# Retention attention on one core: the loop over pairs of images written out on every engine, with waits on constants

## The chip, the cores and the metric

The kernel runs on one core of a Trainium2 chip. The metric is the device time in microseconds (us), from the median of several executions. A core has five engines that run their own instruction streams side by side and meet only over semaphores: TensorE (PE, with its weight loads listed as PEld), VectorE (DVE), ScalarE (ACT), GpSimd (POOL) and SyncE (SP), which here only issues transfers.

## The reference, cut to what matters

A small image model: tokens are made of 64 images (196 tokens of 192 features each), then comes an attention block without a softmax, then a mixture of 8 experts. The change is in the attention block, of which this is the core:

```python
def _L0_attn_ref(x, Wq, Wk, Wv, Wg, Wo, gn_weight, gn_bias):
    B, T, _ = x.shape                                   # 64, 196, 192
    Q = _xpos((x @ Wq).reshape(B, T, H, DQK), 1.0)      # H = 6 heads, DQK = 128
    K = _xpos((x @ Wk).reshape(B, T, H, DQK), -1.0)     # a rotation by position
    V = (x @ Wv).reshape(B, T, H, DV)                   # DV = 64
    scores = jnp.einsum('bihd,bjhd->bhij', Q, K) * DQK ** (-0.5)
    scores = scores * _decay_mask(T)[None]              # causal decay in place of softmax
    out = jnp.einsum('bhij,bjhv->bihv', scores, V)
    concat = out.reshape(B, T, H * DV)
    g = concat.transpose(0, 2, 1).reshape(B, H, DV, T)
    mean = jnp.mean(g, axis=(2, 3), keepdims=True)
    var = jnp.var(g, axis=(2, 3), keepdims=True)
    g = (g - mean) / jnp.sqrt(var + 1e-05)              # a norm over each head
    g = g.reshape(B, H * DV, T) * gn_weight[None, :, None] + gn_bias[None, :, None]
    return g.transpose(0, 2, 1) * jax.nn.silu(x @ Wg) @ Wo
```

Its result is added to the tokens, these are normalized, routed to one of the experts by a softmax over 8 logits, and go through that expert.

## The kernel before

The program has three stages one after the other, each with a block of five instruction streams: `tokenize`, `attend` and `experts`. Only `attend` is touched. It treats the 64 images as 32 pairs (`PAIRS`); the two images of a pair lie side by side in the free dimension of most tiles.

The work on a pair is a pipeline over four pairs. While pair p is projected to queries, keys, values and gates (`project`, `values`, `gates` on TensorE) and its first scores are made, pair p - 1 gets its last scores and outputs, its group norm and its gate, pair p - 2 its output projection and residual, and pair p - 3 its routing and its dispatch to the experts' rows. In the function `pair(r, par)` of each engine the names `now`, `gated`, `added` and `routed` say which of the four are there; `p = r * 2 + par`.

In one pair TensorE runs six projections of a head pair's queries or keys (L668 and L676 are the two halves of a product with 192 rows of contraction, 128 and 64), two products for the values and two for the gates by the same lines, the scores (L738), the outputs (L752), the projection of pair p - 2 (L772) and some small matmuls. For each of the six projections ScalarE copies the PSUM bank with its halves exchanged (L865), VectorE multiplies the bank by the cosines (`straighten`, L1041), GpSimd multiplies the copy by the sines (L955) and adds the two (L963). The banks are few, so that TensorE waits for `straighten` before it may write a bank again: the third `project` waits for the first `straighten`, and the second `values` for the fourth. VectorE further applies the decay mask to the scores (`decay`, L1051), takes statistics (L1068, L1139, L1142), adds the residual (L1133), and does the small arithmetic of the norms and the routing. Dependent steps of this arithmetic are chained by `Chain.link`: each step adds one to a semaphore of VectorE's own and the next waits for its count.

The order of the work on each engine is written out by hand in `pair`. The pairs 0 to 3 are written out in the program; a hardware loop (`Fori`) from round 2 to 15 then runs the pairs 4 to 31, two in a round; and three more calls of `pair` let the pipeline run empty. SP's stream, which loads the tokens and residuals of each pair, has a loop from round 1 to 14. Since `r` is a register in the loops, the wait values, such as `p * 6 + (n + 1)`, are worked out by register instructions, and so are those of the chain:

```python
    def enter(self, i, per):
        self.per, self.base = per, self.n
        self.off = i * per + self.base
        self.n = 0
```

`chain.enter(r - 2, PER_ROUND)` makes each later count `off + n`, with `off` in a register; a round has 60 links. The heads of the loops stand at L850 (TensorE), L942 (ScalarE), L1007 (GpSimd), L1259 (VectorE) and L646 (SP).

Of the kernel before, what the change touches and what calls it, by code (L numbers as in the profile page):

```python
# [30 lines left out]
PAIRS = B // 2  # L31
# [124 lines left out]
def later(r):  # L156

    return not isinstance(r, int) or r > 0
# [344 lines left out]
def attend(nc, a, h_dram, z_dram, xT, prob, count, groups):  # L503
    with ExitStack() as ctx:
# [90 lines left out]
        def live(q):  # L595

            return not isinstance(q, int) or 0 <= q < PAIRS
# [13 lines left out]
        @block.sync  # L611
        def _(sp):
            def load_x(p, par):
                sp.dma_start(x[:, par], xT[:, :, bass.ds(p * 2, 2)]).then_inc(x_in[par], 16)

            def load_residual(p, par):
                for t, rows in enumerate(CHUNKS):
                    sp.dma_start(hres[0:rows.stop - rows.start, par, t::2, E:],
                                 h_dram[rows, bass.ds(p * 2, 2)]).then_inc(res_in[par], 16)

            def next_residual(p, par):

                sp.wait_ge(res_added, p * 2 - 2)
                load_residual(p, par)

            def load_flat(t, name, signal):
                dims = " ".join("abcd"[:len(t.shape) - 1])
                src = a[name]
                if len(t.shape) > 2:
                    sizes = dict(zip("abcd", t.shape[1:]))  # L630
                    src = src.rearrange(f"p ({dims}) -> p {dims}", **sizes)
                sp.dma_start(t[:], src).then_inc(signal, 16)

            load_x(0, 0)
            for t, name in qk_loads:
                load_flat(t, name, qk_weights_in)
            load_x(1, 1)
            for t, name in loads:
                load_flat(t, name, weights_in)
            sp.wait_ge(ones_made, 1)  # L640
            load_residual(0, 0)
            load_residual(1, 1)

            sp.wait_ge(g_made, 2)
            load_x(2, 0)
            with sp.Fori(1, PAIRS // 2 - 1) as r:  # L646
                for par in range(2):

                    sp.wait_ge(g_made, r * 4 + par * 2)
                    load_x(r * 2 + (par + 1), 1 - par)  # L650
                    next_residual(r * 2 + par, par)
            sp.wait_ge(g_made, PAIRS * 2 - 4)
            load_x(PAIRS - 1, 1)
            next_residual(PAIRS - 2, 0)
            next_residual(PAIRS - 1, 1)
            for dst, src in plan.loads:
                sp.dma_start(dst, src).then_inc(plan_in, 16)
            mark_empty(sp, range(0, E // 2))
            sp.wait_ge(filled, 16 * (E + 1))

        @block.tensor
        def _(pe):
# [181 lines left out]
                    outputs(p, 1)  # L844

            pe.wait_ge(ones_made, 1)
            for r in range(2):
                for par in range(2):
                    pair(r, par)
            with pe.Fori(2, PAIRS // 2) as r:  # L850
                for par in range(2):
                    pair(r, par)
            pair(PAIRS // 2, 0)
# [3 lines left out]
        @block.scalar  # L857
        def _(act):
            def swap(p, n):

                act.wait_ge(qk_made, p * 6 + (n + 1))
                if later(p) or n >= 2:

                    act.wait_ge(qk_rotated, p * 6 + (n - 1))
                act.activation(swapped[:, n % 2].rearrange("p t i n -> p t (i n)"),  # L865
                               pj[QK_SLOT[n]][:, ::-1, 0:2 * N], ACT.Copy).then_inc(qk_swapped, 1)

            def copy_outputs(p, par, hp):
                act.wait_ge(o_made, p * 3 + (hp + 1))
                if hp == 0 and later(p) and later(p - 1):  # L870

                    act.wait_ge(wo_made, p * 2 - 2)
                act.activation(cc[:, par, hp].rearrange("p i n -> p (i n)"), o_bank[:, 0:2 * N], ACT.Copy).then_inc(o_copied, 1)  # L873

            def exponentiate(tail, par):
                act.wait_ge(z_shifted, tail + 1)
                act.activation(row[:, par, :, RSTD], ny[:, 2 * NP:], ACT.Copy)
                act.activation(row[:, par, :, TOKEN], tid[:, bass.ds(tail * 4, 4)], ACT.Copy)
                act.activation(ez[:], z[:], ACT.Exp).then_inc(z_exped, 1)

            def copy_values(p, i):
                act.wait_ge(v_made, p * 2 + (i + 1))
                if later(p):

                    act.wait_ge(o_made, p * 3)
                    act.wait_ge(z_scaled, p)
                act.activation(v[:, i], pj[i][:, :, 0:H * DV + E], ACT.Copy).then_inc(v_copied, 1)

            def half_tanh(p, par, part):

                act.wait_ge(g_made, p * 2 + (part + 1))
                if later(p) and later(p - 1):

                    act.wait_ge(gated_ready, p - 1)
                bank = pj[G_SLOT[part]]
                if part == 0:
                    dst, src = gate[:, par, 0:2].rearrange("p m i n -> p m (i n)"), bank[:, :, 0:2 * N]
                else:
                    dst, src = gate[:, par, 2], bank[:, :, 0:N]
                act.activation(dst, src, ACT.Tanh, scale=0.5).then_inc(g_tanh, 1)  # L900

            def normalize_outputs(tail, par, i):

                act.wait_ge(scale_ready, tail + 1)
                for m in range(NP):
                    ins = act.activation(cc[:, par, m, i], cc[:, par, m, i], ACT.Identity,
                                         bias=gb[:, m, i:i + 1], scale=ga[:, m, i:i + 1])
                ins.then_inc(outputs_normalized, 1)

            def pair(r, par):  # L910
                p = r * 2 + par
                now, gated, added, routed = live(p), live(p - 1), live(p - 2), live(p - 3)
                if now:
                    swap(p, 0)
                    swap(p, 1)
                if gated:
                    copy_outputs(p - 1, 1 - par, 2)
                if now:
                    swap(p, 2)
                if routed:  # L920
                    exponentiate(p - 3, 1 - par)
                if now:
                    swap(p, 3)
                    copy_values(p, 0)
                    copy_values(p, 1)
                    half_tanh(p, par, 0)
                    swap(p, 4)
                    swap(p, 5)
                    copy_outputs(p, par, 0)
                if gated:  # L930
                    normalize_outputs(p - 1, 1 - par, 0)
                if now:
                    half_tanh(p, par, 1)
                if gated:
                    normalize_outputs(p - 1, 1 - par, 1)
                if now:
                    copy_outputs(p, par, 1)

            for r in range(2):
                for par in range(2):  # L940
                    pair(r, par)
            with act.Fori(2, PAIRS // 2) as r:  # L942
                for par in range(2):
                    pair(r, par)
            pair(PAIRS // 2, 0)
            pair(PAIRS // 2, 1)
            pair(PAIRS // 2 + 1, 0)
            mark_empty(act, range(E // 2, E + 1))

        @block.gpsimd  # L950
        def _(pool):
# [49 lines left out]
                    rotate(p, par, 5)  # L1001

            pool.wait_ge(qk_weights_in, QK_IN)
            for r in range(2):
                for par in range(2):
                    pair(r, par)
            with pool.Fori(2, PAIRS // 2) as r:  # L1007
                for par in range(2):
                    pair(r, par)
            pair(PAIRS // 2, 0)  # L1010
# [5 lines left out]
        def _(dve):  # L1016
            chain = Chain(dve, chain_sem)
# [235 lines left out]
                if now:  # L1253
                    output_statistics(p, par, 0)

            for r in range(2):
                for par in range(2):
                    pair(r, par)
            with dve.Fori(2, PAIRS // 2) as r:  # L1259
                chain.enter(r - 2, PER_ROUND)  # L1260
                for par in range(2):
                    pair(r, par)
            chain.leave(PAIRS // 2 - 2)
            pair(PAIRS // 2, 0)
            pair(PAIRS // 2, 1)
            pair(PAIRS // 2 + 1, 0)
# [8 lines left out]
                        scratch[0][:, 0:E * plan.NK].rearrange("p (e k) -> p e k", e=E),  # L1275
                        scratch[1][:, 0:E * E].rearrange("p (e k) -> p e k", e=E),
                        scratch[2][:, 0:NG * E].rearrange("p (g e) -> p g e", e=E), count, groups)


PER_ROUND = 60  # L1280


def experts(nc, a, z_dram, limits_dram, prob, groups, out):
# [539 lines left out]
```

## Time and profile before

| | us |
|---|---|
| median of 3 runs (lowest, highest) | 2011.93 (2010.38, 2013.2) |
| the profiled execution | 2007.67 |
| its span, first to last instruction | 2005.6 |

The profiled execution's span is what the trace shows; 2.07 us lie around it. Of the span, the attention stage's pairs take the time from 264 us on, the loop over pairs from 405.73 to 1435 us, and the end of the stage reaches to about 1480 us. In a row of the timeline the time in brackets is how long the engine was idle before the instruction, and behind the arrow stands what ended that; "issue" means that the engine waited for nothing that the profile shows.

### The profile page before, as it was taken

To read this page: it belongs to the slowest core of one execution; us is meant where nothing else is said; L and a number is where in the kernel's file an instruction comes from. 1 tells how busy PE (TensorE), PEld (TensorE's weight loads), DVE (VectorE), ACT (ScalarE), POOL (GpSimd) and SP (SyncE) were. 2 spreads that over 40 slices of the span, in tenths; PEclk is the share of its full clock that TensorE was granted. 3 is DMA by queue.
4 is the path that set the end of the run, shared out by engine and by line. 5 is a ranking of instruction groups with operands and counts; after the bars stand their busy time and mean duration, and the time that the engine had idled before them with its cause. 6 is when DMAs were issued, how large, how long until landed. Compare 5 with 4: busy or idle time off the path is not lost. (4 is left out here: it accounts for less than half of the span.)

```text
span 2005.6 us, 41743 instructions
## 1 busy us (share of the span) xinstructions
PE 1836.5 (92%) x12324; PEld 1276.9 (64%) x12324; DVE 1412.6 (70%) x4191; ACT 749.2 (37%) x1800; POOL 1014.8 (51%) x709
## 2 busy tenths in 40 slices
PE   5778879999999999999999999999729999999997
PEld 2344446666666666666666666666518888888886
DVE  6888825777777777687786787777736767665654
ACT  4666623333333323323333333333214434444443
POOL 0000037677776777777777777677522222344343
PEclk8776679999999999999999999999959999999999
DMA  8999740000000100000000001000046555576662
GB/s 345 384 364 362 290 131 17 27 30 27 27 29 27 35 21 30 32 27 27 29 26 27 29 26 32 24 29 25 19 129 206 180 197 168 184 250 218 205 220 72
DMA packets 135263, 226.91 MB, mean 113 GB/s; under 512 B 35454, under 2 KB 103815, under 8 KB 135022
## 3 DMA queue, kind: packets, MB, share of 16 engines
q1 hardware_dynamic: 118862, 203.90, 29.8%
q0 software_dynamic: 14928, 20.88, 3.1%
q10 hardware_dynamic: 1360, 1.00, 0.2%
q14 instruction: 89, 0.73, 0.1%
q8 instruction: 24, 0.39, 0.1%
HBM read 180.53 MB, written 37.28 MB: 109 GB/s over the span
## 5 line engine op out<-in xcount | busy, mean ns | idle before, releaser
L955 POOL TENSOR_TENSOR att_swapped<-att_swapped,att_sin_t 128x784 f32<-128x784 f32 x192 | 355.6, 1852 | 416.5 <-ACT att_swapped L865 415.7
L963 POOL TENSOR_TENSOR att_rot<-att_rot,att_swapped 128x784 f32<-128x784 f32 x192 | 355.7, 1853 | 96.4 <-DVE att_rot L1041 91.0
L668 PE MATMUL pj<-att_x,att_wqk 128*128 128x392 f32 x768 | 298.8, 512 | 10.0 <-DMA att_sin_t<-in_c_sin 10.0
L865 ACT ACTIVATE att_swapped<-pj 128x784 f32<-128x784 f32 x192 | 158.0, 823 | 373.3 <-PE pj L676 295.6
L1722 POOL DMA_INDIRECT out<-ffn_y,ffn_token x112 | 115.0, 1027 | 280.3 <-DVE ffn_y L1468 255.1
L738 PEld LDWEIGHTS s_bank<-att_rot 64*128 64x128 f32 (+1 forms) x3072 | 211.4, 162 | 60.2 <-issue 11.2
L1051 DVE TENSOR_TENSOR att_sm<-s_bank,att_mask 128x528 f32<-128x528 f32 x192 | 135.7, 707 | 155.8 <-PE s_bank L738 113.1
L1693 ACT ACTIVATE ffn_hid<-ffn_h,ffn_b 128x256 f32<-128x256 f32 x336 | 134.9, 474 | 281.2 <-PE ffn_h L1605 279.8
L1618 PE MATMUL ffn_o<-ffn_w,ffn_hid 128*128 128x192 f32 x1344 | 229.2, 327 | 0.0
L1618 PEld LDWEIGHTS ffn_o<-ffn_w,ffn_hid 128*128 128x128 f32 x1344 | 217.0, 190 | 0.6 <-issue 0.3
L738 PE MATMUL s_bank<-att_rot 64*128 64x196 f32 (+1 forms) x3072 | 211.1, 276 | 5.5 <-POOL att_rot L963 5.5
L1041 DVE TENSOR_TENSOR att_rot<-pj,att_cos_t 128x784 f32<-128x784 f32 x192 | 186.2, 970 | 41.6 <-ACT att_swapped L865 35.8
L668 PEld LDWEIGHTS pj<-att_x,att_wqk 128*128 128x128 f32 x768 | 135.1, 190 | 114.6 <-issue 36.4
L676 PE MATMUL pj<-att_x,att_wqk 64*128 64x392 f32 x768 | 176.1, 536 | 16.8 <-DVE att_rot L1041 16.8
L970 POOL DMA_INDIRECT dispatched<-att_row,att_slot_i x128 | 135.2, 1056 | 108.1 <-DVE att_slot_i L1184 76.0
L424 PE MATMUL tok<-tok_patches,tok_mix 128*64 128x192 f32 x784 | 124.7, 459 | 44.3 <-DVE tok_mix L368 41.4
L1601 PE MATMUL ffn_h<-ffn_xfT,ffn_w 128*128 128x256 f32 x672 | 158.5, 386 | 0.8 <-ACT ffn_xfT L1684 0.8
L772 PE MATMUL m_bank<-att_wo,att_cc 128*128 128x200 f32 (+1 forms) x768 | 146.0, 340 | 11.2 <-DVE att_cc L1121 10.3
L772 PEld LDWEIGHTS m_bank<-att_wo,att_cc 128*128 128x128 f32 (+1 forms) x768 | 118.7, 167 | 32.3 <-DVE att_cc L1121 10.6
L1601 PEld LDWEIGHTS ffn_h<-ffn_xfT,ffn_w 128*128 128x128 f32 x672 | 127.4, 194 | 16.7 <-issue 1.4
L368 DVE SCALAR_TENSOR_TENSOR tok_mix<-tok_patches,tok_mwb,tok_mix 128x128 f32<-128x128 f32 x392 | 120.1, 348 | 21.1 <-ACT tok_mix L297 4.3
L873 ACT ACTIVATE att_cc<-o_bank 128x392 f32<-128x392 f32 x96 | 47.2, 491 | 198.5 <-PE o_bank L752 198.5
(167 smaller groups left out, 2751.9 us busy)
## 6 DMA issues: line engine op xcount, KB each, us to landing
tok_patches<-in_patches SPq DMA_DIRECT2D x98, 768.0 KB, 6.3
ffn_w<-in_w SPq DMA_DIRECT2D x112, 576.0 KB
att_x<-xT SPq DMA_DIRECT2D x32, 392.0 KB, 2.8
ffn_rows<-dispatched SPq DMA_DIRECT2D x56, 196.0 KB, 2.8
h_rows<-tok_hs SPq DMA_DIRECT2D x98, 96.5 KB, 5.6
att_hres<-h_rows SPq DMA_DIRECT2D x32, 193.0 KB
ffn_b<-in_b SPq DMA_DIRECT2D x56, 96.0 KB
ffn_fix_rows<-dispatched SPq DMA_DIRECT2D x24, 196.0 KB
```

The costliest lines, as they stand in the source:

```text
L668: ins = pe.matmul(out(side), lhs(side, slice(0, 128), 1 - side, side), rhs(side, slice(0, 128), 1 - side, side), start=first, stop=not first)
L676: ins = pe.matmul(out(side), lhs(side, at, side, 2), rhs(side, at, side, 2), start=first, stop=not first)
L738: ins = pe.matmul(s_bank[0:keys.stop - keys.start, j, t * N:t * N + N - keys.start], k[:, keys], q[:, keys.start:N], start=(part == 0), st ...
L772: ins = pe.matmul(m_bank[0:rows.stop - rows.start, t * (E + D):(t + 1) * (E + D)], cc[:, par, m, i, rows], wo[:, m], start=(m == 0), stop= ...
L865: act.activation(swapped[:, n % 2].rearrange("p t i n -> p t (i n)"), pj[QK_SLOT[n]][:, ::-1, 0:2 * N], ACT.Copy).then_inc(qk_swapped, 1)
L955: pool.tensor_tensor(swapped[:, n % 2], swapped[:, n % 2], sin_t[:, n % 2].unsqueeze(2).broadcast_to([128, 2, 2, N]), ALU.mult).then_inc(q ...
L963: pool.tensor_tensor(dst, dst, swapped[:, n % 2], ALU.add).then_inc(qk_rotated, 1)
L970: pool.indirect_dma_start(z_dram, bass.IndirectOffsetOnAxis(ap=slot_i[0:n, par, t:t + 1], axis=0), row[0:n, par, t, E:], None).then_inc(ro ...
L1041: dve.tensor_tensor(rot[:, head_slot(par, n // 2), n % 2], pj[QK_SLOT[n]][:, :, 0:2 * N].rearrange("p t (i n) -> p t i n", i=2), cos_t[:, ...
L1051: dve.tensor_tensor(sm[:, i], s_bank[:, :, 0:WIDE], mask[:, 2 * hp:2 * hp + 2], ALU.mult).then_inc(s_decayed, 1)
L1601: pe.matmul(h_out(m), w1[:, s, m * 128:(m + 1) * 128], xfT[:, s, 1 - m % 2], start=(m < 4), stop=False, skip_group_check=True)
L1618: ins = pe.matmul(o_bank[s % 2][:, t * D:(t + 1) * D], hid[:, s, m, t * 128:(t + 1) * 128], w2[:, s, m], start=(m == 0), stop=(m == FM - 1))
```

## The change

On all five engines the hardware loop over rounds becomes a loop of the program that writes the kernel: every round is written out, `r` is a number, and every wait has a constant value. The chain's counts on VectorE become constants too; `chain.enter`, `chain.leave` and `PER_ROUND` go. The order of the work on each engine, the tiles and the transfers stay as they are. The instruction streams of the stage grow from 2 + 1 rounds (and the tail) to 16 rounds.

```diff
@@ SP
-            with sp.Fori(1, PAIRS // 2 - 1) as r:
+            for r in range(1, PAIRS // 2 - 1):
                 for par in range(2):
 
                     sp.wait_ge(g_made, r * 4 + par * 2)
@@ TensorE
             pe.wait_ge(ones_made, 1)
-            for r in range(2):
-                for par in range(2):
-                    pair(r, par)
-            with pe.Fori(2, PAIRS // 2) as r:
+            for r in range(PAIRS // 2):
                 for par in range(2):
                     pair(r, par)
             pair(PAIRS // 2, 0)
@@ ScalarE
-            for r in range(2):
-                for par in range(2):
-                    pair(r, par)
-            with act.Fori(2, PAIRS // 2) as r:
+            for r in range(PAIRS // 2):
                 for par in range(2):
                     pair(r, par)
@@ GpSimd
-            for r in range(2):
-                for par in range(2):
-                    pair(r, par)
-            with pool.Fori(2, PAIRS // 2) as r:
+            for r in range(PAIRS // 2):
                 for par in range(2):
                     pair(r, par)
@@ VectorE
-            for r in range(2):
+            for r in range(PAIRS // 2):
                 for par in range(2):
                     pair(r, par)
-            with dve.Fori(2, PAIRS // 2) as r:
-                chain.enter(r - 2, PER_ROUND)
-                for par in range(2):
-                    pair(r, par)
-            chain.leave(PAIRS // 2 - 2)
             pair(PAIRS // 2, 0)
             pair(PAIRS // 2, 1)
             pair(PAIRS // 2 + 1, 0)
@@
-
-
-PER_ROUND = 60
```

## Rows read from the trace of the kernel before

**Rows 1.** The page: engines' busy us, share of the span, instructions
```profile
PE 1836.5 (92%) x12324; PEld 1276.9 (64%) x12324; DVE 1412.6 (70%) x4191; ACT 749.2 (37%) x1800; POOL 1014.8 (51%) x709
```
**Rows 2.** Windows of pairs 3, 6, 7: length; busy PE, PEld, DVE, ACT, POOL; clock; DMA
```profile
369.88:405.73 35.85, 35.46 (x262) 23.05 (x258) 27.77 (x74) 11.91 (x23) 26.60 (x18) 1.00 0.09 29
...
477.67:515.29 37.62, 35.67 (x261) 23.12 (x257) 27.88 (x74) 11.90 (x23) 26.57 (x18) 1.00 0.09 28
515.29:551.30 36.01, 35.45 (x261) 23.04 (x257) 27.96 (x74) 11.89 (x23) 26.54 (x18) 1.00 0.09 28
```
**Rows 3.** Waits of TensorE, 405.73 to 1399.66 us: total us, times, longest
```profile
PE pj L676 <- DVE att_rot L1041: 16.8, 12, 1.4
PE pj L668 <- DVE att_rot L1041: 14.7, 27, 0.6
```
**Rows 4.** Timeline of VectorE where a pair begins: pair 3, pair 6, pair 32
```profile
372.50 0.62 DVE L1068 BATCH_NORM_STATS2 att_gst<-att_cc 128x6 f32<-128x196 f32 x2
373.28 0.71 DVE L1051 TENSOR_TENSOR att_sm<-s_bank,att_mask 128x528 f32<-128x528 f32 x1 [0.16 <-PE s_bank L738]
...
480.29 0.61 DVE L1068 BATCH_NORM_STATS2 att_gst<-att_cc 128x6 f32<-128x196 f32 x2
483.99 0.71 DVE L1051 TENSOR_TENSOR att_sm<-s_bank,att_mask 128x528 f32<-128x528 f32 x1 [3.08 <-issue]
...
1438.28 0.62 DVE L1068 BATCH_NORM_STATS2 att_gst<-att_cc 128x6 f32<-128x196 f32 x2
1438.82 0.68 DVE L1051 TENSOR_TENSOR att_sm<-s_bank,att_mask 128x528 f32<-128x528 f32 x1
```
**Rows 5.** Waits of VectorE, 405.73 to 1500 us and whole span alike: total, times, longest
```profile
DVE att_sm L1051 <- issue: 37.9, 12, 3.4
```
**Rows 6.** The loops' heads, L1259 and L850: ns shortest, median, longest
```profile
L1259 DVEq COMPARE_BRANCH  x14: 55/63/74, 478.8 to 1436.8; - x14
L850 PEldq COMPARE_BRANCH  x14: 76/208/221, 476.7 to 1434.7; - x14
```
**Rows 7.** DMA queues, 300 to 400 us, then 480 to 1390 us
```profile
q8 instruction: 6, 0.10, 0.4%
q14 instruction: 2, 0.02, 0.1%
...
q14 instruction: 63, 0.52, 0.2%
```
**Rows 8.** Timeline of TensorE at the third projection: pair 3, pair 6
```profile
377.42 1.18 PE L738 MATMUL s_bank<-att_rot 64*128 64x196 f32 x16
378.43 0.88 PE L676 MATMUL pj<-att_x,att_wqk 64*128 64x392 f32 x4
...
485.21 1.18 PE L738 MATMUL s_bank<-att_rot 64*128 64x196 f32 x16
487.79 0.93 PE L676 MATMUL pj<-att_x,att_wqk 64*128 64x392 f32 x4 [1.40 <-DVE att_rot L1041]
```
**Rows 9.** Timeline at the second values product: pair 3, then pair 5
```profile
390.35 0.93 PE L668 MATMUL pj<-att_wv,att_x 128*128 128x392 f32 x2 [0.39 <-DVE att_rot L1041]
...
461.27 0.97 DVE L1041 TENSOR_TENSOR att_rot<-pj,att_cos_t 128x784 f32<-128x784 f32 x1 [0.19 <-DVE att_row L1142]
462.30 0.93 PE L668 MATMUL pj<-att_wv,att_x 128*128 128x392 f32 x2 [0.55 <-DVE att_rot L1041]
```
**Rows 10.** Timeline: first projection of pairs 4, 22, 23, 31; a GpSimd addition
```profile
405.73 0.60 PE L668 MATMUL pj<-att_x,att_wqk 128*128 128x392 f32 x1
...
1066.71 0.60 PE L668 MATMUL pj<-att_x,att_wqk 128*128 128x392 f32 x1
1068.38 2.86 POOL L963 TENSOR_TENSOR att_rot<-att_rot,att_swapped 128x784 f32<-128x784 f32 x1
1105.15 0.60 PE L668 MATMUL pj<-att_x,att_wqk 128*128 128x392 f32 x1
...
1399.66 0.60 PE L668 MATMUL pj<-att_x,att_wqk 128*128 128x392 f32 x1
```

## The prediction

> **What bounds the kernel now.** I read the page first, for the shape of the run: TensorE is busy 92% of the span, VectorE 70%, GpSimd 51% and the rest less [rows 1]. Then I cut that stage into single pairs of images by the first projection matmul of each, and read the busy time of the engines in each cut [rows 2]; the granted clock is 1.00, its upper level of 2.4 GHz, in all of them, so the clock is no term of the sum. The reader is to see three kinds of pair. Pair 3 is the last of the four that are written out already, and the only one of those with every part of the work in it (residual of pair 1, dispatch of pair 0): 35.85 us. Pair 6, the first half of a round that was reached over the loop's branch, takes 37.62 us. Pair 7, the second half, takes 36.01 us. TensorE's busy time is 35.46, 35.67 and 35.45 us in them: the same work, so what differs is waiting. In a pair TensorE therefore stands still for 0.4 us (written out), nearly 2 us (first half) or 0.56 us (second half).
>
> Next, the waits of TensorE between the starts of pair 4 and pair 31 [rows 3]: VectorE's `straighten` (L1041) is what it waited for, at L676 twelve times with 16.8 us in all, and at L668 27 times with 14.7 us. So the stage is bound by TensorE, with two points in a pair where VectorE is late. Each belongs to one part of the change.
>
> **Part 1: the branch of VectorE's loop, 13 times.** Around the branch the timeline of VectorE [rows 4] shows the last statistics (L1068) at 480.29 us, and then the first decay of the next pair (L1051) only at 483.99, idle for 3.08 us with nothing that the profile shows to wait for ("issue"). Where the same code follows without a branch (start of pair 3), L1068 starts at 372.50 and L1051 at 373.28: 0.78 us instead of 3.70. And where the loop ends and its branch falls through (1438 us) it is 0.54 us. So the taken branch makes VectorE late by 3.70 - 0.78 = 2.9 us, and not taking it costs nothing that can be seen. In the stage this idle time comes to 37.9 us in 12 places [rows 5]; the thirteenth is put down to another releaser. The branch instruction itself takes 55 to 74 ns [rows 6], so the price isn't its execution. The instruction queue q14 moved 63 packets of 8 KB in the 910 us from 480 to 1390 us, five for each round of 73.6 us, though the loop holds the same code each time, and only 2 in 100 us of written-out code [rows 7]: VectorE's place in the code seems to be fetched anew at each round. TensorE's own loop does the opposite: its queue q8 moved 6 packets between 300 and 400 us and has no line at all in the loop.
>
> What of it lies on the path: L1041 follows the decay. TensorE would start its third projection (L676) right behind the scores (L738): in pair 3, 378.43 - 377.42 = 1.01 us after them. In pair 6 it is 487.79 - 485.21 = 2.58 us, with 1.40 us of waiting for L1041 [rows 8]. The rest of the 2.9 us is slack that VectorE had. The loss on the path is thus 2.58 - 1.01 = 1.57 us, and by the cuts 37.62 - 36.01 = 1.61 us. Fourteen passes have 13 taken branches: 13 x 1.61 = 20.9 us. The branches of the other queues go with the same edit and are counted at nothing: TensorE's branch takes 76 to 221 ns [rows 6] and the first of them, at 476.7, comes a microsecond before the matmul that opens pair 6 at 477.67 [rows 2, 6], so it is hidden; those of ScalarE, GpSimd and SP sit where these engines wait for TensorE anyway.
>
> Where this stall goes, the next one late is TensorE itself: pair 3 shows no wait at L676.
>
> **Part 2: sums for the wait values.** In the loop each wait's value and each link of VectorE's chain is computed from the round number by register instructions. The path sees them at one point: VectorE's L1041 of the fourth projection stands behind the row statistics (L1142), idle for 0.19 us in the loop, and the second `values` matmul (L668) waits for it [rows 9]. Written out, TensorE waits 0.39 us there, in the loop 0.55 us. The difference of 0.16 us is that of the pairs' times, 36.01 - 35.85 [rows 2]. Twenty-eight pairs lie in the loop: 28 x 0.16 = 4.5 us. Elsewhere the register work lies under waits for TensorE.
>
> **Part 3: what is added, the code itself.** Nothing is computed, moved or ordered otherwise; SP's transfers keep their place behind the same waits. What is new is that 28 pairs of straight code must be brought in, also for TensorE, whose loop needed none. From below the cost is zero: pair 3 had such packets running (six in 100 us, or two in a pair) and has neither an idle entry of TensorE beyond the 0.39 us above nor a later end than the second halves of the rounds; VectorE's twelve "issue" waits at L1051 all lie behind 405.73 us, none in the written-out pairs [rows 5]. A gain is excluded, because a fetch only takes away. From above, the price of one fetch that arrives late is the branch's 1.61 us on the path. I take zero, as the row nearest to the new code is the written-out pair itself; the other end is a rival below.
>
> Two waits that pair 3 doesn't have yet come back as constants (for an older dispatch at L1131, for the prefix at L769). Their events are a pair old when they are asked for; I count nothing, and at most one 0.16 us step per pair, 4.5 us, for the range.
>
> **The sum.** From the start of pair 4 to that of pair 31 pass 1399.66 - 405.73 = 993.93 us [rows 10]. Twenty-seven written-out pairs would take 27 x 35.85 = 967.9 us. With 0.16 us for pair 31 the gain is 26.1 us. By parts it is 20.9 + 4.5 = 25.4 us, and the missing 0.8 us is one round: pair 22 took 1105.15 - 1066.71 = 38.44 us, because a GpSimd addition took 2.86 us in place of 1.85 [rows 10]. That isn't the branch's and may come again or not, so I take 26 us. The profiled execution would go from 2007.67 us (span 2005.6 and 2.1 around it) to 1981.7. The median of the runs shown, 2011.93, lies 4.3 us above it with the same program, and I carry that over: 2011.93 - 26 = 1985.9 us.
>
> **The rivals.**
>
> *Half a gain.* The written-out pairs settle at the loop's 36.0 us, because the two waits that return, or the longer run of straight code, cost VectorE what the sums did. Then part 1 alone is left: 2011.93 - 20.9 = 1991 us. For it: pair 3 is a single sample. Against: its matmuls follow one another as those of the second halves do except at the one point named.
>
> *The branch is cheap.* If the 3.08 us were not the branch's (a wait that the profile doesn't show and that constants keep), only its own instruction and the sums would go: 13 x 0.07 + 4.5 = 5.4 us, or 2006.5 us. Against it stands the fall-through at 1438 us. This is also what a page says. The Trainium skill (Advanced Engine Details and Errata, section Control Flow Timing) gives about 108 ns for a compare-and-branch; by it the branches would be worth 13 x 0.108 = 1.4 us, an estimate from that page, and the whole change about 6 us. The rows agree for the instruction itself and disagree for what follows it.
>
> *Slower: TensorE starves for code.* If each of q8's packets made TensorE stop once TensorE runs through new code for a millisecond, there would be 6 per 100 us over 28 x 35.85 = 1004 us, or 60 packets; from 26 / 60 = 0.43 us each on the change loses. At the 1.61 us that VectorE's late fetch costs the path it is 97 us, less 26: 2011.9 + 71 = 2083 us. For it: the loop's silence on q8 shows that today TensorE needs none of this. Against: the two packets of pair 3 left no mark on TensorE.
>
> **How the numbers follow.** Full gain 0.82, half a gain 0.10, cheap branch 0.03, starving 0.03, and 0.02 for a gain beyond all this, such as the 0.39 us wait of L668 going too (28 x 0.39 = 11 us more; pair 3 has it, so I see no reason). What a measurement of this kernel can tell from no change is about 0.2%, 4 us; full, half and cheap branch all lie beyond it on the fast side. Faster 0.95, same 0.02, slower 0.03. The range takes in the runs' own spread (2010.38 to 2013.2) around the full gain, the disturbed round, and the half gain: 1982 to 1991.
>
> **What would show it.** Right: all pairs from 4 on last 35.85 us by TensorE's first projection; no "issue" idle at L1051; TensorE's wait at L676 gone, and 29 waits of 0.39 us left at L668; q8 with some 80 packets instead of 24, q14 with fewer than 89. Wrong: an "issue" wait at another line of VectorE or TensorE at regular distance (fetches late), pairs at 36.0 us (half), or a wait of 1.4 us still at L676 in every other pair (not the branch).

## The result and the profile after

The changed kernel takes 1987.37 us in the median (1986.26 to 1991.01), the kernel before beside it 2011.16 us: a ratio of 0.9886, with a 95% interval of 0.9867 to 0.9905, or 23.8 us less. The profiled execution takes 1986.30 us with a span of 1984.5, where before it was 2007.67 and 2005.6.

The stage, cut as before into single pairs (length; then busy time of PE, PEld, DVE, ACT and POOL; clock, DMA share, GB/s): pairs 3, 6, 7 and 22 of the changed kernel. The first three answer to [rows 2].

```profile
370.11:405.95 35.84, 35.46 (x262) 23.07 (x258) 27.79 (x74) 11.89 (x24) 26.58 (x18) 1.00 0.09 29
477.61:513.45 35.84, 35.46 (x262) 23.07 (x258) 27.79 (x74) 11.89 (x24) 26.52 (x18) 1.00 0.09 29
513.45:549.28 35.83, 35.45 (x262) 23.07 (x258) 27.85 (x74) 11.88 (x24) 26.52 (x18) 1.00 0.09 29
1050.96:1090.93 39.97, 37.35 (x261) 23.73 (x257) 26.96 (x74) 11.88 (x23) 29.54 (x19) 0.96 0.08 26
```

Of the 27 pairs from 4 to 30, 23 now take what pair 3 takes, 35.83 to 35.85 us, and first and second halves of a round no longer differ. Three others lie near (pair 23: 35.99, pair 28: 35.29, pair 30: 36.15 us). Pair 22 does not: 39.97 us, at a mean clock of 0.96. The start of pair 6 on VectorE (the answer to [rows 4]) and on TensorE (to [rows 8]):

```profile
480.22 0.62 DVE L1059 BATCH_NORM_STATS2 att_gst<-att_cc 128x6 f32<-128x196 f32 x2
481.01 0.71 DVE L1042 TENSOR_TENSOR att_sm<-s_bank,att_mask 128x528 f32<-128x528 f32 x1 [0.17 <-PE s_bank L738]
```

```profile
485.15 1.18 PE L738 MATMUL s_bank<-att_rot 64*128 64x196 f32 x16
486.16 0.88 PE L676 MATMUL pj<-att_x,att_wqk 64*128 64x392 f32 x4
```

(L1059, L1042 and L1032 of the changed kernel are L1068, L1051 and L1041 of the one before.) The decay starts 0.79 us behind the statistics, not 3.70, and the third projection 1.01 us behind the scores, not 2.58, with no wait. What is left of TensorE's waits between pair 4 and pair 31 (the answer to [rows 3]):

```profile
PE pj L668 <- DVE att_rot L1032: 10.3, 26, 0.7
PE s_bank L738 <- POOL att_rot L957: 2.2, 1, 2.2
```

The wait at L676 is gone, L668 waits 0.4 us a pair, and one wait of 2.2 us for GpSimd stands alone: it is that of pair 22. The queues that bring code in (packets, MB, share of 16 engines), whole span:

```profile
q8 instruction: 77, 1.26, 0.3%
q14 instruction: 54, 0.44, 0.1%
```

The kernel before had 24 on q8 and 89 on q14. TensorE's written-out code comes over q8 now, and the repeated packets of q14 are gone.

Where the 21.1 us of the profiled spans lie, by stretches (tokens; pairs 0 to 3; pairs 4 to 30; the end of the stage; experts), first after, then the loop and the experts of before:

```profile
0.00:264.80 264.80, 200.54 (x1078) 101.04 (x1078) 208.94 (x800) 152.99 (x590) 0.95 (x5) 0.69 0.93 342
264.80:405.95 141.15, 138.60 (x938) 87.83 (x938) 77.83 (x191) 43.76 (x71) 91.62 (x55) 0.95 0.13 40
405.95:1377.54 971.59, 959.03 (x6943) 623.50 (x6939) 747.30 (x1972) 320.87 (x596) 716.99 (x460) 1.00 0.10 29
1377.54:1476.07 98.53, 50.91 (x376) 35.57 (x372) 58.31 (x209) 18.63 (x44) 41.95 (x31) 0.79 0.19 56
1476.07:1984.50 508.43, 493.07 (x2998) 432.78 (x2998) 316.04 (x1021) 210.98 (x503) 161.43 (x160) 0.98 0.59 191
```

```profile
405.73:1399.66 993.93, 960.20 (x6944) 623.11 (x6940) 751.44 (x1972) 321.21 (x596) 718.03 (x460) 1.00 0.09 28
...
1498.22:2005.60 507.38, 492.10 (x2998) 431.94 (x2998) 316.17 (x1021) 211.31 (x503) 162.11 (x160) 0.98 0.59 191
```

The pairs give 993.93 - 971.59 = 22.3 us. The other stretches, whose code is the same but for that of pair 31, give 1.2 us back, most of it the experts (508.43 against 507.38).

### The profile page after: what moved, and what is told of

It is laid out like the page before. It is cut to its first block and busy times, and to the rows that moved or that the text cites. A ratio compares the mean times of both kernels' runs of the same rounds, so it can differ in the third digit from the quotient of the medians.

```text
span 1984.5 us, 39386 instructions
## 1 busy us (share of the span) xinstructions
PE 1842.2 (93%) x12324; PEld 1280.7 (65%) x12324; DVE 1408.4 (71%) x4191; ACT 747.2 (38%) x1800; POOL 1012.9 (51%) x709
## 5 line engine op out<-in xcount | busy, mean ns | idle before, releaser
L668 PE MATMUL pj<-att_x,att_wqk 128*128 128x392 f32 x768 | 299.6, 513 | 10.7 <-DMA att_sin_t<-in_c_sin 10.7
L738 PEld LDWEIGHTS s_bank<-att_rot 64*128 64x128 f32 (+1 forms) x3072 | 211.8, 163 | 60.1 <-issue 9.5
L1042 DVE TENSOR_TENSOR att_sm<-s_bank,att_mask 128x528 f32<-128x528 f32 x192 | 135.6, 706 | 119.8 <-PE s_bank L738 112.8
L738 PE MATMUL s_bank<-att_rot 64*128 64x196 f32 (+1 forms) x3072 | 211.5, 277 | 5.6 <-POOL att_rot L957 5.6
L1032 DVE TENSOR_TENSOR att_rot<-pj,att_cos_t 128x784 f32<-128x784 f32 x192 | 185.8, 968 | 38.9 <-ACT att_swapped L862 37.5
L668 PEld LDWEIGHTS pj<-att_x,att_wqk 128*128 128x128 f32 x768 | 135.8, 191 | 116.0 <-issue 37.5
L964 POOL DMA_INDIRECT dispatched<-att_row,att_slot_i x128 | 134.9, 1054 | 107.9 <-DVE att_slot_i L1175 75.7
L676 PE MATMUL pj<-att_x,att_wqk 64*128 64x392 f32 x768 | 175.8, 535 | 0.0
L424 PE MATMUL tok<-tok_patches,tok_mix 128*64 128x192 f32 x784 | 129.4, 474 | 37.7 <-DVE tok_mix L368 34.3
L772 PE MATMUL m_bank<-att_wo,att_cc 128*128 128x200 f32 (+1 forms) x768 | 145.5, 340 | 11.2 <-DVE att_cc L1112 10.3
L772 PEld LDWEIGHTS m_bank<-att_wo,att_cc 128*128 128x128 f32 (+1 forms) x768 | 118.7, 167 | 31.8 <-DVE att_cc L1112 10.6
L1447 DVE TENSOR_TENSOR ffn_made<-ffn_o,ffn_b 128x384 f32<-128x384 f32 x56 | 31.2, 557 | 124.5 <-PE ffn_o L1601 124.5
```

What stands on the lines that cost most here:

```text
L668: ins = pe.matmul(out(side), lhs(side, slice(0, 128), 1 - side, side), rhs(side, slice(0, 128), 1 - side, side), start=first, stop=not first)
L676: ins = pe.matmul(out(side), lhs(side, at, side, 2), rhs(side, at, side, 2), start=first, stop=not first)
L738: ins = pe.matmul(s_bank[0:keys.stop - keys.start, j, t * N:t * N + N - keys.start], k[:, keys], q[:, keys.start:N], start=(part == 0), st ...
L772: ins = pe.matmul(m_bank[0:rows.stop - rows.start, t * (E + D):(t + 1) * (E + D)], cc[:, par, m, i, rows], wo[:, m], start=(m == 0), stop= ...
L964: pool.indirect_dma_start(z_dram, bass.IndirectOffsetOnAxis(ap=slot_i[0:n, par, t:t + 1], axis=0), row[0:n, par, t, E:], None).then_inc(ro ...
L1032: dve.tensor_tensor(rot[:, head_slot(par, n // 2), n % 2], pj[QK_SLOT[n]][:, :, 0:2 * N].rearrange("p t (i n) -> p t i n", i=2), cos_t[:, ...
```

## The experiments

**VectorE alone written out.** TensorE, ScalarE, GpSimd and SP keep their loops; in the kernel before only this is changed:

```diff
-            for r in range(2):
+            for r in range(PAIRS // 2):
                 for par in range(2):
                     pair(r, par)
-            with dve.Fori(2, PAIRS // 2) as r:
-                chain.enter(r - 2, PER_ROUND)
-                for par in range(2):
-                    pair(r, par)
-            chain.leave(PAIRS // 2 - 2)
```

> VectorE's loop alone is written out with constant waits; TensorE, ScalarE, GpSimd and SP keep their loops and their register sums. Theory (all of the gain is VectorE's: 13 taken branches at 1.61 us and 28 pairs at 0.16 us): as fast as the whole change, 1986 to 1988 us, every pair 35.83 us, no idle time without a releaser at the first decay of a pair, and q8 without packets in the loop. Rival (the other engines' loops or sums cost something on the path too): pairs longer than 35.83 us, so that 28 pairs lose at least 28 x 0.1 = 3 us against the whole change. Rival (TensorE's written-out code costs it something that the loop does not): faster than the whole change by up to 3 us.

Measured: 1989.17 us (1987.26 to 1989.96), ratio 0.9888 [0.9872, 0.9905], that of the whole change. Pairs 6 and 7, and the code packets between 480 and 1370 us, where q8 has none:

```profile
478.39:514.22 35.83, 35.45 (x262) 23.04 (x258) 27.83 (x74) 11.88 (x24) 26.51 (x18) 1.00 0.09 29
514.22:550.05 35.83, 35.45 (x261) 23.05 (x257) 27.91 (x74) 11.88 (x23) 26.50 (x18) 1.00 0.09 28
```

```profile
q14 instruction: 19, 0.16, 0.1%
```

Within the spread of the runs, all of the gain is VectorE's. TensorE runs its pairs in the same time from its loop, with no code to fetch, and from straight code that is fetched; so the fetch costs it nothing that can be seen, and neither do its register sums.

**All but VectorE written out.** The counterpart: the whole change with VectorE's loop put back.

```diff
-            for r in range(PAIRS // 2):
+            for r in range(2):
                 for par in range(2):
                     pair(r, par)
+            with dve.Fori(2, PAIRS // 2) as r:
+                chain.enter(r - 2, PER_ROUND)
+                for par in range(2):
+                    pair(r, par)
+            chain.leave(PAIRS // 2 - 2)
```

> TensorE, ScalarE, GpSimd and SP are written out with constants, VectorE keeps its loop. Theory: no gain, 2010 to 2012 us; first halves of the rounds 37.6 us, second halves 36.0 us as before, 3.1 us idle at VectorE's first decay in every second pair. Rival (the others' sums carry part of the gain): second halves below 35.95 us and some 2 to 5 us gained.

Measured: 2011.85 us, ratio 1.0 [0.999, 1.0009]: no gain, and the pairs 4 to 30 take 993.96 us, where before they took 993.93. Pairs 6 and 7, and VectorE's wait at the first decay:

```profile
478.51:516.12 37.61, 35.68 (x261) 23.12 (x257) 27.55 (x74) 11.88 (x24) 26.55 (x18) 1.00 0.09 29
516.12:552.13 36.01, 35.46 (x262) 23.06 (x258) 27.87 (x74) 11.89 (x24) 26.54 (x18) 1.00 0.09 30
```

```profile
DVE att_sm L1042 <- issue: 38.5, 12, 3.6
```

Both marks of the loop are back, by VectorE's loop alone.

**Half the branches.** The kernel before with two rounds in each pass of VectorE's loop:

```diff
-            with dve.Fori(2, PAIRS // 2) as r:
-                chain.enter(r - 2, PER_ROUND)
-                for par in range(2):
-                    pair(r, par)
-            chain.leave(PAIRS // 2 - 2)
+            with dve.Fori(1, PAIRS // 4) as s:
+                chain.enter(s - 1, 2 * PER_ROUND)
+                for half in range(2):
+                    for par in range(2):
+                        pair(s * 2 + half, par)
+            chain.leave(PAIRS // 4 - 1)
```

> The kernel before with one edit: VectorE's loop has two rounds, four pairs, in a pass, so that seven passes take 6 branches in place of 13, and all register sums stay. Theory (a fixed price for each taken branch): 7 x 1.61 = 11.3 us less than before, about 2000 us; 37.6 us only for the first of each four pairs, 36.0 us for the other three. Rival (the price grows with the length of the loop, since more code has to be brought in again): each of the 6 stalls longer than 3.1 us at VectorE, and less than 8 us gained.

Measured: 1999.73 us, ratio 0.9939 [0.9923, 0.9956]. Pairs 6, 7, 8 and 9, of which 8 is the first of a pass, and VectorE's wait:

```profile
478.59:514.52 35.93, 35.45 (x261) 23.05 (x257) 27.90 (x74) 11.88 (x24) 26.53 (x18) 1.00 0.09 28
514.52:550.52 36.00, 35.45 (x261) 23.05 (x257) 27.94 (x74) 11.88 (x23) 26.52 (x18) 1.00 0.09 28
550.52:588.12 37.60, 35.68 (x262) 23.14 (x258) 27.88 (x74) 11.89 (x24) 26.58 (x18) 1.00 0.09 28
588.12:624.12 36.00, 35.45 (x261) 23.05 (x258) 27.90 (x74) 11.89 (x24) 26.53 (x18) 1.00 0.09 28
```

```profile
DVE att_sm L1051 <- issue: 19.1, 6, 3.4
```

Seven branches fewer gain 12.0 us by the medians (11.3 forecast) and 993.93 - 983.59 = 10.3 us by the pairs 4 to 30 of the profiles, where the one ahead of pair 22 gave nothing (more on it below). Six taken branches, six stalls of 19.1 / 6 = 3.2 us, as in the loop of half the length (37.9 / 12). So the price is one for each taken branch, and the same for a body twice as long.

**One pass each.** Meant to keep the sums and drop the branches: VectorE's rounds in fourteen loops of one pass.

```diff
-            for r in range(PAIRS // 2):
+            for r in range(2):
                 for par in range(2):
                     pair(r, par)
+            for R in range(2, PAIRS // 2):
+                with dve.Fori(R, R + 1) as r:
+                    chain.enter(r - R, PER_ROUND)
+                    for par in range(2):
+                        pair(r, par)
+                chain.leave(1)
```

> The whole change, but VectorE's rounds stand in fourteen loops of one pass each, so that its wait values are still summed in registers while no branch is ever taken. Theory (branch and sums are separate prices, 20.9 and 4.5 us): pairs of 36.0 us in both halves, 4.5 us over the whole change, about 1991 to 1992 us. Rival (the stall is due to the loop's own start and register work, not to the branch being taken): the 3.1 us idle time stays in every second pair, and the time is that of before, 2008 to 2012 us. Rival (sums cost nothing by themselves): 1987 us.

Measured: 1990.98 us, ratio 0.9898 [0.9882, 0.9915]. The time is the one expected, and for another reason. The register instructions of the chain's line in the trace (times; shortest, median and longest ns; first and last start) for before, after, this kernel and the next:

```profile
L147 DVEq ALU_OP  x1332: 40/40/52, 29.8 to 1954.5; - x191
```

```profile
L147 DVEq ALU_OP  x506: 40/40/52, 29.5 to 1933.4; - x169
```

```profile
L147 DVEq ALU_OP  x506: 40/40/52, 29.4 to 1938.0; - x169
```

```profile
L147 DVEq ALU_OP  x1345: 40/40/52, 29.6 to 1940.3; - x193
```

This kernel has the 506 of the whole change: with one pass the round number is known, and the sums were folded into constants. So it says nothing on sums. It says that a branch which isn't taken costs next to nothing. All fourteen are in the trace, and pairs 6 and 7 take 35.84 and 35.86 us:

```profile
L1251 DVEq COMPARE_BRANCH  x14: 43/43/49, 479.5 to 1416.2; - x14
478.41:514.25 35.84, 35.45 (x261) 23.04 (x257) 27.84 (x74) 11.88 (x23) 26.50 (x18) 1.00 0.10 29
514.25:550.11 35.86, 35.46 (x261) 23.05 (x258) 27.79 (x74) 11.89 (x24) 26.51 (x18) 1.00 0.09 29
```

By the medians it takes 3.6 us more than the whole change, by the spans of the two profiles 4.6. Of these, 0.8 us lie ahead of pair 4, 0.9 us in the pairs 4 to 30 and 2.7 us between the start of pair 31 and the stage's last matmul: there most of the twelve matmuls of the last output projection (L772) took 0.54 us each in place of 0.33, at a granted clock of 0.50. That is no mark of this kernel's code alone: the profiles of four other kernels here show the same (last section).

**Sums without a loop.** The whole change, with a zero from memory in the round number, so that nothing can be folded:

```diff
-            for r in range(PAIRS // 2):
+            for r in range(2):
                 for par in range(2):
                     pair(r, par)
+            zero = dve.value_load(nought[0:1, 0:1], min_val=0, max_val=1)
+            for R in range(2, PAIRS // 2):
+                chain.enter(zero, PER_ROUND)
+                for par in range(2):
+                    pair(R + zero, par)
+                chain.leave(1)
```

> The whole change, but VectorE's wait values and chain counts of the pairs 4 to 31 are summed in registers again: the round number is a constant plus a zero that VectorE loads from memory, so that the sums can't be folded away, and there is no loop and no branch. Theory (sums cost 0.16 us a pair on the path by themselves, since VectorE computes the value for its fourth projection only behind the row statistics): pairs of 35.93 to 36.01 us, 2.7 to 4.5 us more than the whole change, 1990 to 1992 us. Rival (the 0.16 us came with the loop, as the one-pass loops with their folded sums leave open): pairs of 35.83 us and 1987 us.

Measured: 1991.26 us (1989.57 to 1993.27), ratio 0.9901 [0.9884, 0.9917]. Pairs 6 and 7:

```profile
477.99:513.93 35.94, 35.45 (x261) 23.04 (x257) 27.86 (x74) 11.90 (x23) 26.54 (x18) 1.00 0.09 29
513.93:549.94 36.01, 35.45 (x261) 23.04 (x257) 27.88 (x74) 11.89 (x23) 26.54 (x18) 1.00 0.09 30
```

The register instructions are back (1345 in the last of the four rows above) and with them 0.10 and 0.18 us a pair, without any branch. Sums are a price by themselves: (0.10 + 0.18) x 14 = 3.9 us. That the medians differ by 3.9 us too is in part chance: the spans of the two profiles lie 7.0 us apart. The pairs 4 to 30 and the stretch from there to the stage's last matmul, in this profile:

```profile
406.04:1381.95 975.91, 959.21 (x6943) 622.79 (x6939) 750.08 (x1972) 321.16 (x595) 717.56 (x460) 1.00 0.09 29
1381.95:1457.42 75.47, 53.19 (x376) 37.14 (x372) 51.66 (x184) 17.65 (x42) 36.27 (x26) 0.85 0.06 17
```

The pairs take 4.3 us more than in the whole change (971.59), near the 3.9. The second stretch takes 2.5 us more than the 72.98 us there, most of it by the clock (0.85 in the mean against 0.90), as in the kernel with one pass each.

**VectorE taken off the path.** The whole change with two steps of VectorE exchanged:

```diff
-                if added:
-                    row_statistics(p - 2, par)
                 if now:
                     straighten(p, par, 3)
+                if added:
+                    row_statistics(p - 2, par)
```

> The whole change with two steps of VectorE exchanged: the multiplication for the fourth projection (straighten 3) goes ahead of the row statistics of pair p - 2. Theory (after the change the last wait of TensorE on VectorE in a pair is the 0.38 us at the second values product, and TensorE's own 35.45 us is the floor): this wait goes, pairs of about 35.45 us, 28 x 0.38 = 10.6 us less than the whole change, about 1977 us. Rival (the statistics, now behind, make the first decay or the gates late and TensorE waits there): pairs of 35.8 us or more, 1986 us or slower.

Measured: 1971.30 us (1970.3 to 1972.57), ratio 0.9803 [0.9786, 0.9819]: 16 us faster than the whole change, the best of all kernels here. Pairs 6 and 7, then all of TensorE's waits from pair 4 to pair 31:

```profile
478.33:513.63 35.30, 35.30 (x262) 22.98 (x258) 27.34 (x74) 11.89 (x24) 26.55 (x18) 1.00 0.10 30
513.63:548.92 35.29, 35.29 (x260) 22.98 (x258) 27.32 (x74) 11.88 (x24) 26.51 (x18) 1.00 0.10 30
```

```profile
PE s_bank L738 <- POOL att_rot L957: 2.2, 1, 2.2
```

The wait went, and the pair fell by 0.54 us, more than the 0.38 us that the wait had shown. The "floor" of 35.45 us busy time wasn't one: 0.16 us of it went with the wait. In pair 7 the matmul behind the wait (L668) starts 0.74 us after the start of the one ahead of it (L761) in the whole change, and 0.23 us after it here, 0.13 us before L761 has ended. The wait is counted only from that end on, so what the wait really cost was partly listed as work. The pairs 4 to 30 take 955.43 us, 16.2 us less than in the whole change; 1.6 us of this is pair 22, which takes 37.80 us here at a clock of 1.00.

**The same exchange with the loops left in.** The diff above, on the kernel before.

> The kernel before, loops and all, with the one exchange of the run before (the fourth projection's multiplication ahead of the row statistics). Theory (the sums cost only where VectorE stands on TensorE's path, and this exchange takes VectorE off it): second halves of the rounds at 35.3 us like the written-out pairs with the same exchange, first halves still 1.6 us longer, 36.9 us, so 28 x 0.72 = 20 us less than before, about 1991 us. Rival (the sums cost 0.16 us wherever they are): second halves at 35.45 us, 1995 us. Rival (the branch's stall is no longer on the path either): 1972 us.

Measured: 1991.44 us, ratio 0.9907 [0.9891, 0.9924]. Pairs 6 and 7:

```profile
476.28:513.19 36.91, 35.51 (x261) 23.05 (x257) 27.12 (x74) 11.90 (x23) 26.54 (x18) 1.00 0.09 28
513.19:548.48 35.29, 35.29 (x261) 22.97 (x257) 27.46 (x74) 11.89 (x23) 26.52 (x18) 1.00 0.09 29
```

The second half takes 35.29 us with the register sums all in place: off TensorE's path they cost nothing. The branch still costs 36.91 - 35.29 = 1.62 us.

**The long addition of pair 22.** Two kernels on what sets it. First, eight more indirect transfers:

```diff
-                for t in range(4):
-                    ...
+                for again in range(3 if tail == 0 else 1):
+                    for t in range(4):
+                        ...
+                    if tail == 0 and again < 2:
+                        pool.wait_ge(twice, 64 * again + 64)
```

> The whole change, with the four indirect transfers of pair 0's rows made three times over, eight more in all before the rest. In all kernels so far one addition of GpSimd takes 2.86 us in place of 1.85, in the same pair, the 22nd, after 76 indirect transfers and as GpSimd's 284th tensor operation, and in the whole change that costs 4.1 us in one pair. Theory (it goes by the count of indirect transfers): the long addition and the long pair come two pairs earlier, in pair 20. Rival (it goes by the count of GpSimd's own operations, or the time): pair 22 as before.

Measured: 2001.74 us; pair 4, where GpSimd waits for the repeated transfers, takes 15.5 us more than in the whole change. The long addition didn't move from pair 22:

```profile
1065.47 1.85 POOL L950 TENSOR_TENSOR att_swapped<-att_swapped,att_sin_t 128x784 f32<-128x784 f32 x1
1067.41 2.86 POOL L958 TENSOR_TENSOR att_rot<-att_rot,att_swapped 128x784 f32<-128x784 f32 x1
```

Second, thirteen more GpSimd operations at the start:

```diff
+            pool.memset(spare[:, 0], 0.0).then_inc(spared, 1)
+            pool.wait_ge(spared, 1)
+            for k in range(13):
+                pool.tensor_tensor(spare[:, 1 + k], spare[:, 0], spare[:, 0], ALU.add)
```

> The whole change, with thirteen tiny GpSimd additions on a tile of their own ahead of the first pair; a pair has thirteen GpSimd tensor operations. Theory (the long addition goes by the count of GpSimd's operations): it comes one pair earlier, in the pair numbered 21. Rival (it goes by what is added in that pair, or by the program's place): the same addition as in all other kernels, pair 22. The time is that of the whole change within its spread.

Measured: 1986.94 us (a single run), and again the same addition:

```profile
1052.53 2.86 POOL L959 TENSOR_TENSOR att_rot<-att_rot,att_swapped 128x784 f32<-128x784 f32 x1
```

It goes neither by the transfers nor by the count of operations, nor by the time since the start (1044.8 to 1069.1 us in eleven profiles). It is the last rotation of pair 21 each time, which GpSimd makes while TensorE is at pair 22. Whether the values in that pair or something else make it, stays open.

## Why the prediction was right, point by point

**The direction, the range and the size** held: 1987.37 us against 1985.9, within 1982 to 1991; 23.8 us gained against 26. That it came so near to 1985.9 is in part luck (last point).

**Part 1, the branch**, was right in kind and size. It is VectorE's branch (all but VectorE written out: no gain), one price for each time it is taken (six branches: six stalls), and 1.6 us of it reach the path (36.91 - 35.29 in the loop with the exchange). A branch not taken costs next to nothing. The page of the Trainium skill that spoke against it (Advanced Engine Details and Errata, Control Flow Timing) gives about 108 ns for a compare-and-branch; for the instruction itself the rows have 55 to 74 ns [rows 6], and the price on this engine was what followed. On that, q14 moved five packets a round in the loop [rows 7] and 19 in the same stretch once VectorE alone was written out. Three of the five belong to the branch, as a window of the kernel before shows that begins with it, at 478.78 us, and ends at 485:

```profile
q14 instruction: 3, 0.02, 1.3%
```

At all thirteen taken branches three such packets start 1.0 to 1.3, 3.4 to 3.8 and 5.8 to 6.2 us behind the branch, and the decay starts 5.1 to 5.5 us behind it, each time 1.2 to 1.4 us after the end of the second packet. Behind the branch that falls through (1436.8 us) there is none. The Trainium skill (Runtime: NRT & Kernel Launch, Instruction fetch mechanics) says that a taken branch to a place outside the pages at hand must wait until that code is fetched; the traces agree with it. That the stall is this fetch is shown by these times alone; no run changed the fetch and kept the branch.

**Part 2, the sums**, was right in kind too: 4.5 us forecast, 3.9 us by two pairs of the kernel that keeps them without a loop and 4.3 us by all its pairs from 4 to 30. And they cost only at the point named: with VectorE off the path, none.

**Part 3, the code**, was right at zero: the loop and the straight code of TensorE give the same pairs, 35.83 us. The rival in which TensorE starves for code falls with it, and so does the cheap branch. Half a gain, too: pair 3 was a fair sample.

**The sum** is the step that was mis-sized, by one term. The forecast was 26.0 us for the pairs 4 to 30, the profiles show 22.3. The missing 3.7 us are pair 22: it lies 39.97 - 35.85 = 4.1 us over the forecast, and the 26 others lie 0.5 us under it. I had read its 38.44 us as a first half plus 0.8 us of a chance delay, and left open whether it comes again. It comes in every profile, at the same addition, and its real price was hidden: the wait for GpSimd and the branch's stall lay in the same pair, so that the one covered the other. With the branch gone, pair 22 costs 39.97 - 35.83 = 4.1 us more than its neighbours. With half the branches and none ahead of pair 22, it took 38.49 us, 2.5 us more than its neighbours. The other 1.6 us of the 4.1 are TensorE's clock (last section), which the prediction had as no term of the sum. The change therefore gained nothing in that pair, but lost 1.5 us. A stall that disappears uncovers what stood behind it, and I had asked that of the 13 branches in general and not of the one odd pair.

**From the profile to the median** I carried 4.3 us over. The profiled execution of after stands only 1.1 us below its median. So the profiled execution missed by 4.6 us (1986.30 against 1981.7) and the step to the median by 3.2 us the other way, and what is left, 1.5 us, looks better than the sum was: the gain is 21.1 us by the spans and 23.8 us by the medians, where 26 was forecast.

## What to carry to other kernels

Before writing a loop out, look at the engine that ends last at the loop's head: only an engine that shows an "issue" gap there, and whose lateness the bound engine then waits for, has something to give; here one of five loops paid it all, and writing out that one alone is enough. Take a written-out prologue as the measure of what straight code will cost, and compare its pairs with the loop's one by one; and where one pair of many is odd, ask what two delays in it are hiding from each other. Register sums cost nothing here except directly behind a dependent step on the path, and there moving the step was worth more (16 us) than removing the sums (4 us).

## What the runs showed of the hardware

A single GpSimd addition of 2.86 us instead of 1.85 made TensorE wait 2.2 us, and in the changed kernel TensorE's clock then fell. Its matmuls behind that wait, and two windows over them, after and before:

```profile
1055.64 1.35 PE L738 MATMUL s_bank<-att_rot 64*128 64x196 f32 x16 [2.23 <-POOL att_rot L957]
1056.77 1.62 PE L676 MATMUL pj<-att_x,att_wqk 64*128 64x392 f32 x4
1058.32 2.35 PE L668 MATMUL pj<-att_x,att_wqk 128*128 128x392 f32 x4
```

```profile
1056.00:1058.00 2.00, 2.00 (x20) 1.19 (x16) 0.94 (x3) 0.00 (x0) 1.58 (x2) 0.62 0.03 8
1058.00:1060.00 2.00, 2.00 (x5) 1.05 (x4) 1.32 (x4) 0.00 (x0) 0.00 (x0) 0.52 0.00 0
```

```profile
1072.00:1074.00 2.00, 2.00 (x19) 1.15 (x17) 0.76 (x2) 0.00 (x0) 1.25 (x2) 1.00 0.01 4
1074.00:1076.00 2.00, 2.00 (x12) 1.63 (x11) 1.59 (x5) 0.83 (x1) 0.28 (x1) 1.00 0.00 0
```

L676 and L668 took 1.62 and 2.35 us there instead of 0.88 and 1.58. The granted clock is 0.62 and 0.52 in the mean of the two windows, so mostly at the lower level of 1.2 GHz, against 1.00 after the same wait of 2.23 us in the kernel before. From the start of L738 to that of the next output projection (L772) pass 4.87 us instead of 3.24, so that fall is some 1.6 us of the 4.1. It came in the six kernels whose pairs take 35.83 to 36.01 us without a branch, and in none of those with VectorE's branch nor in the fastest one. Why the same wait lowers the clock in some and not in others isn't settled by these runs.

The clock differs in a second place. Behind a wait of 10.3 us for the last pair's group norm, most of the last twelve matmuls of L772 took 0.54 us each at a granted clock of 0.50 in five of the eleven profiles (all but VectorE written out, one pass each, half the branches, sums without a loop, eight more transfers), and 0.33 us at 1.00 in the six others. It makes the stretch from pair 31 to the stage's last matmul 75.1 to 75.7 us long instead of 72.8 to 73.7. So a difference of 2 us between two kernels here says little until the pairs are compared by themselves.

Not every taken branch stalls. VectorE has loops of 110 and 131 instructions in the other two stages (L400, L1571 of the kernel before), and there the next instruction of any kind starts 0.13 to 0.19 us behind the branch. Behind the branch of the loop changed here it is 1.4 to 1.6 us with 269 instructions in a pass, and 1.4 us with the 536 of two rounds.
